# The bias of v moved into the projection's bias row, v copied by ScalarE, two pieces made on GpSimd, and the engines' orders rewritten, in a transformer block of four images

## What was changed

The attention weights of a row sum to one, so the bias of v adds a constant row to the attention output, and its product with W_proj can be added to b_proj once. `bias_high` (ScalarE) and `bias_low` (VectorE) spread the bias over 128 columns in two parts, `bias_product` (TensorE, 12 matmuls) multiplies it with W_proj, and `bias_row` (VectorE) adds the result to `bp`. `v_out` then has no bias to add: two copies on ScalarE in place of two additions on VectorE, for each image. The third pieces of image 1 are made by GpSimd. The lists of steps of all engines are rewritten, with other places for table loads of ScalarE, for the spins, for the stacking transfers and for the last image's first hidden layers. The diff, cut to the functions and to the orders of the first part and of the end:

```diff
+        bvc = columns_of(NC)
...
+        bv_hi, bv_lo = g_hi[0][:, :, 0:P], g_lo[0][:, :, 0:P]
+        s_bvhi, s_bvlo, s_cb, s_bp = sem("s_bvhi"), sem("s_bvlo"), sem("s_cb"), sem("s_bp")
...
             load_w_in()
-            for e in range(3):
-                stack(0, 0, e)
+            stack(0, 0, 0)
             stack(0, 1, 1)
+            stack(0, 0, 1)
             stack(0, 1, 2)
+            stack(0, 0, 2)
+            load_x(2)
+            stack(1, 1, 1)
             stack(1, 0, 0)
-            load_x(2)
+            stack(1, 0, 2)
             stack(1, 0, 1)
-            stack(1, 1, 1)
-            load_x(3)
-            stack(1, 0, 2)
+            stack(1, 1, 2)
             max_rows(0, 0)
-            stack(1, 1, 2)
             max_rows(0, 1)
             max_rows(1, 0)
...
+            def third_piece(b, i):
+
+                pool.wait_ge(s_p1[i], b + 1)
+                pool.tensor_tensor(piece[b % 2][2][:, two(i), :], qk[:, two(i), :], piece[b % 2][1][:, two(i), :],
+                                   ALU.subtract).then_inc(s_p2[i], 1)
+
             def residual_bias(b):
 
                 pool.wait_ge(s_scaled, b + 1)
                 if b == 0:
-                    pool.wait_ge(d_rowp, 16)
+                    pool.wait_ge(s_bp, 1)
...
             norm_factors(1)
             wi_low(0)
+            wo_low(0)
             residual_factors(0)
+            third_piece(1, 0)
             wi_low(1)
-            residual_factors(1)
+            third_piece(1, 1)
             for e in range(2, 5):
                 wi_low(e)
-            wo_low(0)
             wo_low(1)
+            residual_factors(1)
             residual_scale(0)
+            residual_bias(0)
+            wi_low(5)
             wo_low(2)
             residual_scale(1)
-            residual_bias(0)
             wo_low(3)
-            residual_bias(1)
+            wi_low(6)
...
+            def v_out(b):
+                act.wait_ge(s_vp, b + 1)
+                if b == 0:
+                    act.wait_ge(s_ones, 1)
+                if b >= 1:
+                    act.wait_ge(s_pv, G * b)
+                for tt in range(NT):
+                    last = act.activation(v_aug[:, tt, :, 0:DH], half(ps_v(b), tt).rearrange("p (h d) -> p h d", d=DH), ACT.Copy)
+                last.then_inc(s_vaug, 1)
+
+            def bias_high():
+
+                act.wait_ge(d_cols, 16)
+                for c in range(NC):
+                    last = act.activation(bv_hi[:, c, :], ident, ACT.Identity, bias=bvc[:, c:c + 1], scale=0.0)
+                last.then_inc(s_bvhi, 1)
 
...
             load_table(ACT.Gelu_apprx_tanh)
             wa_high(0)
+            load_table(ACT.Gelu_apprx_tanh)
+            load_table(ACT.Exp)
             znT_out(0)
+            b_out_high()
+            bias_high()
             wa_high(1)
+            identity()
             qk_out(0, 0)
-            identity()
             qk_out(0, 1)
+            wo_high(0)
             znT_out(1)
-            b_out_high()
             first_k_pieces(0)
             wi_high(0)
             qk_out(1, 0)
-            wo_high(0)
+            qk_out(1, 1)
+            v_out(0)
+            second_piece(1, 1)
+            second_piece(1, 0)
             wo_high(1)
-            qk_out(1, 1)
-            second_piece(1, 0)
+            first_k_pieces(1)
+            max_rows_out(0, 0)
             wi_high(1)
-            second_piece(1, 1)
-            first_k_pieces(1)
-            load_table(ACT.Exp)
-            max_rows_out(0, 0)
...
             exp(0, 14)
             exp(0, 15)
+            v_out(1)
             o_out(0)
             for h in range(4):
                 exp(1, h)
             oT_high(0)
+            wo_high(2)
...
+            gelu(2, 4)
             o_out(3)
-            gelu(2, 4)
             gelu(2, 5)
             oT_high(3)
             gelu(2, 6)
+            x2T_high(3)
+            load_table(ACT.Gelu_apprx_tanh)
             gelu(2, 7)
-            x2T_high(3)
+            gelu(3, 0)
             logits(3)
             load_table(ACT.Exp)
             logits_exp(3)
-            for e in range(8):
+            for e in range(1, 6):
                 gelu(3, e)
             load_table(ACT.Gelu_apprx_tanh)
+            gelu(3, 6)
+            gelu(3, 7)
 
...
             def remainder(b, i):
 
                 dve.wait_ge(s_p0, 2 * b + i + 1)
+                if b == 1 or b == 2:
+                    dve.wait_ge(s_p2[i], b)
...
-            def v_out(b):
-                dve.wait_ge(s_vp, b + 1)
-                if b == 0:
-                    dve.wait_ge(s_ones, 1)
-                    dve.wait_ge(d_rowp, 16)
-                if b >= 1:
-                    dve.wait_ge(s_pv, G * b)
-                for tt in range(NT):
-                    ins = dve.tensor_tensor(v_aug[:, tt, :, 0:DH],
-                                            half(ps_v(b), tt).rearrange("p (h d) -> p h d", d=DH),
-                                            bv.rearrange("p (h d) -> p h d", d=DH), ALU.add)
-                ins.then_inc(s_vaug, 1)
+            def bias_low():
+
+                dve.wait_ge(s_bvhi, 1)
+                for c in range(NC):
+                    ins = dve.tensor_scalar(bv_lo[:, c, :], bv_hi[:, c, :].bitcast(F32), -1.0, bvc[:, c:c + 1],
+                                            ALU.mult, ALU.add)
+                ins.then_inc(s_bvlo, 1)
+
+            def bias_row():
+
+                dve.wait_ge(s_cb, 1)
+                dve.wait_ge(d_rowp, 16)
+                dve.tensor_tensor(bp, half(ps_t[1], 0), bp, ALU.add).then_inc(s_bp, 1)
 
...
             remainder(0, 0)
             second_norm(1)
+            remainder(0, 1)
             second_piece(0, 0)
-            remainder(0, 1)
+            second_piece(0, 1)
             third_piece(0, 0)
-            second_piece(0, 1)
             zn_split(1)
+            b_out_low()
             third_piece(0, 1)
-            v_out(0)
-            b_out_low()
+            bias_low()
             remainder(1, 0)
-            for h in range(3):
+            remainder(1, 1)
+            for h in range(7):
                 head_max(0, h)
-            remainder(1, 1)
-            for h in range(3, 8):
-                head_max(0, h)
+            bias_row()
+            head_max(0, 7)
             max_piece(0, 0, 0)
-            third_piece(1, 0)
             max_piece(0, 0, 1)
             head_max(0, 8)
             max_piece(0, 0, 2)
-            third_piece(1, 1)
             max_piece(0, 0, 3)
             for h in range(9, 16):
                 head_max(0, h)
-            for i in range(4):
-                max_piece(0, 1, i)
-            for h in range(8):
+            max_piece(0, 1, 0)
+            max_piece(0, 1, 1)
+            head_max(1, 0)
+            max_piece(0, 1, 2)
+            max_piece(0, 1, 3)
+            for h in range(1, 8):
                 head_max(1, h)
             for i in range(3):
                 max_piece(1, 0, i)
             head_max(1, 8)
-            head_max(1, 9)
             max_piece(1, 0, 3)
-            for h in range(10, 13):
+            for h in range(9, 15):
                 head_max(1, h)
-            v_out(1)
-            head_max(1, 13)
-            head_max(1, 14)
...
+            def bias_product():
+
+                pe.wait_ge(s_wa, 2)
+                pe.wait_ge(s_bvlo, 1)
+                product(half(ps_t[1], 0), [
+                    pr for c in range(NC)
+                    for pr in three(bv_hi[:, c, :], bv_lo[:, c, :], wa_hi[:, c, OP:OR], wa_lo[:, c, OP:OR])
+                ]).then_inc(s_cb, 1)
+
...
+                if h == 1 and b == 0:
+                    pe.wait_ge(s_bp, 1)
...
             spin(20)
             spin(4)
+            spin(4)
             tok(1)
-            spin(4)
             zn_transposes(0)
             spin(4)
             spin(6)
...
             qk_product(0, 1)
             zn_transposes(1)
             v_product(0)
-            spin(6)
             qk_product(1, 0)
             qk_product(1, 1)
-            spin(2)
+            bias_product()
+            spin(6)
             scores(0, 0)
-            spin(2)
             scores(0, 1)
             spin(2)
             scores(0, 2)
+            spin(2)
             scores(0, 3)
+            scores(0, 4)
             spin(2)
             spin(2)
-            scores(0, 4)
-            spin(2)
-            spin(6)
-            for h in range(5, 8):
-                scores(0, h)
-            spin(6)
-            scores(0, 8)
-            scores(0, 9)
-            spin(2)
-            v_product(1)
-            spin(2)
-            max_transposes(0, 0)
-            for h in range(10, 13):
-                scores(0, h)
+            scores(0, 5)
             spin(2)
             spin(2)
+            scores(0, 6)
+            spin(6)
+            scores(0, 7)
+            scores(0, 8)
+            v_product(1)
+            scores(0, 9)
+            spin(6)
+            max_transposes(0, 0)
```

(167 more changed lines are left out.)

90 lines of the change are left out of this document (44 added, 46 removed).

## The program it belongs to

```python
h = layernorm(einsum('bnf,fd->bnd', patchify(x), W)) * gamma      # no weight but gamma
z = layernorm(h)
zn = layernorm(z) * ln_w + ln_b
q, k, v = split(zn @ W_qkv + b_qkv)                                # 16 heads of 16
attn = softmax(q @ k.T / 4)
h = h + z + (attn @ v) @ W_proj + b_proj
x2 = layernorm(h)
p, e = top_k(softmax(x2 @ router_w), 2)
h = h + sum over the two e of p * (gelu(x2 @ w_in[e] + b_in[e]) @ w_out[e] + b_out[e])
```

## Baseline

| | before |
|---|---|
| time, median of 3 | 228.71 us (227.64 to 228.97) |
| profiled execution, its own time | 228.2 us |
| its span | 226.7 us |
| PE (matmuls) busy | 211.7 us, 93% |
| PEld (weight loads) busy | 177.5 us, 78% |
| DVE (VectorE) busy | 147.9 us, 65% |
| ACT (ScalarE) busy | 138.2 us, 61% |
| POOL (GpSimd) busy | 104.0 us, 46% |
| b_out_low on DVE (L1065), once | 964 ns |
| dummy products (L1511), 112 | 18.3 us |
| ScalarE table load, each | 1283 ns |

### Profiler output for the unedited kernel

How to read it: one execution, slowest core, us unless ns; L and a number is a source line. 1 busy time by engine, 2 the same in 40 slices (tenths; PEclk the granted TensorE clock), 3 DMA queues, 4 the chain that set the end, 5 groups by cost and what they waited for, 6 DMA issues and landing times.

```text
span 226.7 us, 4765 instructions
## 1 busy us (share of the span) xinstructions
PE 211.7 (93%) x1776; PEld 177.5 (78%) x1776; DVE 147.9 (65%) x398; ACT 138.2 (61%) x270; POOL 104.0 (46%) x98
## 2 busy tenths in 40 slices
PE   7996869899899999999999999999999999899994
PEld 5875746554576789999998677988995589799994
DVE  1289957987758775978888653489774035754335
ACT  2115583197658877436658969836669795386451
POOL 8522272049921087899088200640350946305450
PEclk9999997999999999999999999999999999999999
DMA  6995977100000023400000005500010000001001
GB/s 183 366 422 237 231 197 204 51 2 5 1 2 3 0 72 99 112 4 0 0 3 4 3 10 165 155 1 3 0 48 7 0 3 0 0 3 46 0 4 46
DMA packets 10098, 15.26 MB, mean 67 GB/s; under 512 B 1060, under 2 KB 8620, under 8 KB 9820
## 3 DMA queue, kind: packets, MB, share of 16 engines
q1 hardware_dynamic: 8712, 13.28, 18.7%
q10 hardware_dynamic: 1364, 1.68, 2.7%
HBM read 7.52 MB, written 1.05 MB: 38 GB/s over the span
## 4 chain that ended last, share of the span: by engine, by line
PE 77%; DVE 10%; ACT 4%; issue 4%; DMA 2%; SPq 1%; POOL 1%; ACTq 0%; DVEq 0%; POOLq 0%
PE bank L1267 28%; PE bank L1498 12%; PE bank L1389 7%; PE bank L1504 6%; PE bank L1373 5%; PE bank L1341 5%; PE bank L1511 4%; PE bank L1284 3%; DVE neg_max L933 3%; ACT probs L625 3%; DMA k_st<-piece 2%; PE bank L1402 2%; DVE stats L829 1%; PE bank L1427 1%; PE bank L1409 1%
## 5 line engine op out<-in xcount | busy, mean ns | idle before, releaser
L433 POOL TENSOR_TENSOR g_lo<-stage_o,g_hi 128x512 fp32r<-128x512 f32 x31 | 40.4, 1306 | 61.5 <-ACT g_hi L671 59.4
L933 DVE TENSOR_REDUCE neg_max<-bank 128x2 f32<-128x512 f32 x64 | 41.6, 685 | 9.5 <-PE bank L1341 9.2
L625 ACT ACTIVATE probs<-bank 128x512 f32<-128x512 f32 x64 | 35.2, 593 | 8.9 <-PE bank L1373 8.6
L963 DVE SCALAR_TENSOR_TENSOR stage_o<-bank,gate,stage_o 128x256 f32<-128x256 f32 x50 | 21.8, 478 | 24.1 <-PE bank L1504 23.7
L1267 PE MATMUL bank<-x2T_hi,wi_hi 128*128 128x256 f32 x128 | 37.3, 292 | 0.0
L1267 PE MATMUL bank<-x2T_hi,wi_lo 128*128 128x256 f32 x128 | 36.0, 282 | 0.0
L1267 PE MATMUL bank<-x2T_lo,wi_hi 128*128 128x256 f32 x128 | 35.9, 280 | 0.0
L665 ACT ACTIVATE stage_o<-bank,cols 128x256 f32<-128x256 f32 x64 | 26.7, 471 | 12.9 <-PE bank L1267 12.7
L671 ACT ACTIVATE g_hi<-stage_o 128x512 fp32r<-128x512 f32 x32 | 20.2, 632 | 17.0 <-PE bank L1504 16.2
L1341 PE MATMUL bank<-k_st,q_st 96*128 96x256 bf16 x128 | 24.1, 281 | 3.5 <-DMA k_st<-piece 1.5
L1498 PE MATMUL bank<-wo_hi,g_hi 128*128 128x256 f32 x128 | 26.9, 291 | 0.2 <-ACT stage_o L681 0.2
(11 more groups left out here) (134 smaller groups left out, 419.1 us busy)
## 6 DMA issues: line engine op xcount, KB each, us to landing
q_st<-piece SPq DMA_DIRECT2D x24, 128.0 KB, 2.5
k_st<-piece SPq DMA_DIRECT2D x18, 128.0 KB, 2.6
wo_raw<-w_out_dram SPq DMA_DIRECT2D x1, 2048.0 KB, 13.0
wi_raw<-w_in_dram SPq DMA_DIRECT2D x1, 2048.0 KB, 17.2
xs<-xT_dram SPq DMA_DIRECT2D x4, 336.0 KB, 4.4
k_st<-piece ACTq DMA_DIRECT2D x6, 128.0 KB, 3.5
out_dram<-stage_o SPq DMA_DIRECT2D x3, 256.0 KB, 2.2
wa_raw<-w_attn_dram SPq DMA_DIRECT2D x1, 520.0 KB, 8.8
```

Of the source, the lines that this page charges most:

```text
L433: pool.tensor_tensor(g_lo[e % 2][:], g[e % 2][:], g_hi[e % 2][:].bitcast(F32), ALU.subtract).then_inc(s_glo, 1)
L625: act.activation(probs[:, h % (2 * G), :, :], both(ps_t[h % 2]), ACT.Exp, scale=SCALE).then_inc(s_exp, 1)
L933: dve.tensor_reduce(neg_max[:, :, h], both(ps_s[h % 2]), AX, ALU.max, negate=True).then_inc(s_max, 1)
L963: ins = dve.scalar_tensor_tensor(out=a[:, tt, :], in0=half(ps_expert(b, e), tt), scalar=gate[b % 2][:, tt, e:e + 1], in1=a[:, tt, :], op0= ...
```

## Expected

The prediction took VectorE, reading score maxima between 30 and 60 us, as the pace, with TensorE almost without a gap from 80 us. Sum: 228.7 - 2.9 + 0.9 + 0.2 = 226.9 us, range 224.6 to 229.6.

## On the chip

The kernel now needs 0.68% less time.

The changed kernel takes 226.89 us (median of 19 runs, 225.93 to 227.35) where the kernel before takes 228.37 us: a ratio of 0.9932, 95% interval 0.9916 to 0.9948. It is 1.5 us faster. Its profiled execution took 226.1 us, with a span of 224.5 us.

A forecast was written before the change was run, and what follows sets the result against it.

The forecast's parts named there:

- the room between 30 and 60 us: Between 30 and 60 us, scores in two banks wait for VectorE's maxima; some 2 us net gain expected there.
- Third pieces 1.55 us: Image 1's two third pieces, 0.77 us each, leave VectorE after image 0's scores have begun: 1.55 us less.
- remainder 0.95 us: One remainder, two at 0.477 us, moves ahead into the wait for the stacking transfers: 0.95 us off VectorE.
- 0.4 us for the bias row: One addition for the bias row is put back on VectorE, about 0.4 us.
- 0.83 us off VectorE: Image 1's copy of v, two at 0.416 us, leaves VectorE after image 0's scores have begun.
- 0.9 us given back by ScalarE: Given back for TensorE's load, the dummy products and ScalarE's two 0.47 us copies before image 0's attention output: 0.9 us.
- The bias product fits in the wait for the first stacking transfer: Ahead of the first scores, 12 matmuls of 1.41 us fit in the stacking transfer's 4.2 us.
- the scores may start some tenths later: Small bias remainder (0.96 us) ahead of image 0's last third piece may start image 0's scores some tenths later.
- The new orders behind 80 us: Behind 80 us, the new orders can win or lose single waits of half a microsecond.
- The way to the other side: Stacking chain grows 0.96 us, TensorE's order eats relief, table loads of 1.28 us: 230.5 us; over 1% slower 0.17.

## Review

### Why the prediction was right, and where it was not

Forecast were 226.9 us; the measured time is 226.89 us, 0.9932 of the kernel before (0.9916 to 0.9948), so 1.5 us faster. The sum came out by luck: two of its terms were mis-sized, in opposite directions, and TensorE's clock, which makes much of the difference, was not in it.

**The main cause** is twofold. First, TensorE keeps its full clock while image 0's scores run. In the kernel before the granted clock was 0.88 between 31 and 45 us; eight dummy products took 1.92 us for an estimated 1.04 us, the scores behind them came late, and VectorE, which takes the scores' maxima, stood idle for 1.28 us. Of 76 executions of the kernel before, 57 had such a clock (0.992 or 0.993 over the whole span; median 228.35 us), and the 19 that kept it at 0.998 or more have a median of 227.14 us. The changed kernel kept it in all its 19 and takes 226.89 us. So at the same clock the medians differ by 0.25 us, within groups that range over some 1.5 us, and the rest of the 1.5 us of gain goes with the clock. How much of this is the clock's own price is not shown, as executions that keep it may be those whose transfers landed early; the trace of the kernel before puts the price at 0.9 to 1.3 us (an estimate from the 0.88 us by which those dummies were longer and VectorE's wait of 1.28 us). No kernel before with the clock kept on purpose was run.

Second, VectorE is relieved in the same stretch. Two banks of scores wait for the maxima, which VectorE takes one by one, so that other instructions between two maxima hold up the transposed scores behind them. With one remainder and two third pieces put back between the maxima, and all else as changed, the clock was full and the kernel took 228.37 us for 226.89: in the changed orders the relief is worth 1.5 us. Without it the change would lose 1.2 us at the same clock (228.37 for 227.14 us). The bias row on VectorE (0.41 us) and the last layers (0.5 us longer in the traces) are parts of that loss; the rest is open.

The gain is made early: from the first scores to the first transposed scores the kernel before takes 13.25 us and the changed one 11.18 us, and with the changed orders up to about 60 to 80 us and the old ones behind, the kernel took 226.78 us, 0.9932 of the kernel before.

1. *The forecast saw the room between 30 and 60 us, with VectorE as the pace.* The place was right, the pace only in part. In the kernel before VectorE waited 1.28 us of that stretch for TensorE, whose clock had fallen, and the forecast has no term for it. The clock alone is not the gain either: with VectorE's load put back it was full and the gain gone. With the changed matmul order alone the clock fell again, and the kernel took 228.73 us (1.0016).
2. *Third pieces 1.55 us and remainder 0.95 us off the pacing engine, 0.4 us for the bias row on it.* The term of the pieces was mis-sized. It was taken from the mean of eight pieces, 773 ns, which one of 1.39 us lifts; these two took 0.68 us each. With the two alone put back the stretch grew by 0.55 us, not by their 1.36 us, and the kernel took 227.68 us (0.9979): in the changed kernel VectorE idles for 0.47 us at just that place, waiting for TensorE, and this wait took up part of them. The remainder was worth 0.97 us in the stretch, as forecast. What fills the gap to 2.07 us is another 0.55 us from the matmul order and the clock together, the bias row's 0.41 us taken off. Total right, parts not.
3. *v: 0.83 us off VectorE, 0.9 us given back by ScalarE ahead of image 0's attention output.* Mis-sized the other way. A copy without bias took 378 ns on ScalarE, not the 470 ns of the eviction that adds a bias from a column, so 0.7 to 0.8 us a pair. The Trainium skill, "ScalarE: Activation LUTs", section "What ACT_TABLE_LOAD costs", says that each such pointer operand adds about 93 ns; the trace agrees, with 92 ns between the two. From the first transposed scores to image 0's attention transposes nothing was lost (14.46 us before, 14.44 us after), while with the bias back on VectorE it took 14.95 us. In the trace this part is worth 1.1 us over the whole kernel, but that execution took 227.96 us where the kernel's median is 227.05: by the times, 0.9965 (0.9938 to 0.9992) without it for 0.9932 with it, it is not settled that it is worth anything.
4. *The bias product fits in the wait for the first stacking transfer, and the scores may start some tenths later.* Counted from the first matmul on the loaded patches they start at 24.40 us for 24.15 us, the size that was forecast. But kernels with the old early orders on all engines but TensorE, or on all, had 24.15, 24.34 and 24.53 us, so 0.25 us is no more than chance gives, and with the bias product and its parts taken out it was 24.28 us. The reason that was given is not borne out: the small remainder of the experts' output bias took 0.42 us and not 0.96 us. What held up the bias product, by 0.56 us, was the bias' own low part, two instructions of 1.32 us each.
5. *The new orders behind 80 us win or lose single waits of half a microsecond.* Right. Behind the same early part the changed late orders and the old ones give the same time (226.89 and 226.78 us); the traces show waits won and lost, with 0.5 us lost in the last layers (31.6 for 31.1 us). The late orders alone, on the old early part, gave 229.25 us, 1.0049.
6. *The way to the other side: table loads on the path.* It did not come. ScalarE loads its tables 13 times in both kernels, 1283 ns each.

### What to carry to other kernels

When a profile shows a short loop between two engines over two banks, look at what else stands in the waiting engine's list inside that loop: moving it to before the loop, or to an engine with time, is worth about its length, less the idle time that it had filled (here 0.97 us for 0.86 us, and 0.55 us for 1.36 us). A row of busy shares doesn't give this; putting the single instruction back does. Look at the granted clock of every execution before a gain is put down to an order: here the executions of one kernel that kept the clock were 1.2 us faster than its others, nearly as much as the whole gain. And when orders of several engines are cut and joined for an experiment, the list of transfers must come from the same side as the engine that makes what they carry: a mixed list here made a wait of 1.3 us that neither kernel has, and for a while a false cause.

### What the runs showed of the hardware

VectorE and GpSimd hold each other up. In the changed kernel, both engines' timelines around 26 us:

```profile
25.54 0.42 DVE L1115 TENSOR_TENSOR bo<-stage_o,bo 8x256 fp32r<-8x256 f32 x1
25.99 0.69 DVE L964 TENSOR_TENSOR piece<-qk,piece 128x512 bf16<-128x512 f32 x1
26.04 1.78 POOL L463 TENSOR_TENSOR wi_lo<-wi_raw,wi_hi 128x512 fp32r<-128x512 f32 x1 [4.83 <-ACT wi_hi L628]
26.60 2.55 DVE L971 TENSOR_SCALAR g_lo<-g_hi,cols 128x128 fp32r<-128x128 f32 x2
27.79 1.28 POOL L469 TENSOR_TENSOR wo_lo<-wo_raw,wo_hi 128x512 fp32r<-128x512 f32 x1
```

Two VectorE instructions on 128 columns took 1.32 us each, longer than one on 512 columns (0.69 us). The first ends, at 27.8 us, as GpSimd's instruction does, and the second, at 29.1 us, as GpSimd's next one does; that first GpSimd instruction took 1.78 us for a usual 1.28. The small bias remainder took 0.96 us before, beside a running GpSimd instruction, and 0.42 us here, with GpSimd idle. One third piece of image 2 took 1.68 us beside GpSimd, for 0.68 us otherwise, which makes the mean of 852 ns of the changed kernel's six. No run took GpSimd's work away, so this is read from the times that coincide and not shown by itself. The Trainium skill, "GPSIMD Engine Reference", section "Key points", says that GpSimd shares its SBUF interfaces with VectorE, with contention for VectorE instructions that have two SBUF inputs or run in a two-port mode; the rows of the remainder and of the third piece, with two such inputs, agree with it (0.96 us for 0.42, 1.68 for 0.68). In which mode the two instructions on 128 columns ran, no row shows.

TensorE's granted clock fell from its upper level (2.4 GHz) towards its lower one (1.2 GHz), to 0.87 and then 0.56 in 3 us each, in the kernel before, where TensorE had stood idle for 1.54 us ahead of the first scores. It fell too in the profiled executions of the kernel with the new matmul order (1.28 us idle there) and of that with the late part alone (1.92 us). In that of the kernel with v's bias back (1.12 us) it stayed at 1.00, but one of that kernel's 12 executions had 0.992. In the changed kernel the 12 matmuls of the bias product stand in this place; TensorE waits 0.56 us ahead of them and not at all ahead of the scores, and all 70 executions of the kernels with the bias product kept 0.998 or more. That the bias product is what keeps the clock agrees with this, but no run took it out alone, and the kernel with v's bias back, which has none, mostly kept the clock too.
